# Gate scores from the unnormalised rows, another order of the raw weight places, and units 0 to 2 split earlier

**Profile.** How to read it: one execution, slowest core, us unless ns; L and a number is a source line. 1 busy time by engine, 2 the same in 40 slices (tenths; PEclk the granted TensorE clock), 3 DMA queues, 4 the chain that set the end, 5 groups by cost and what they waited for, 6 DMA issues and landing times.

```text
span 409.3 us, 5804 instructions; the slowest of 8 cores (398.6 to 409.3 us)
## 1 busy us (share of the span) xinstructions
PE 332.4 (81%) x2011; PEld 268.1 (66%) x2011; DVE 325.7 (80%) x587; ACT 253.3 (62%) x456; POOL 183.3 (45%) x146
## 2 busy tenths in 40 slices
PE   0499999299995588999314999889798989988994
PEld 0485998289894477846104887768577767766773
DVE  3698699999999999996996657497767968768843
ACT  1287266677765898871424356676777766767730
POOL 1443044500000002230593249678778777886840
PEclk9989999779999899978755799999999999999999
DMA  7937200000000038500654318999999999999901
GB/s 193 300 125 54 40 2 0 0 14 14 14 27 3 15 90 220 165 0 15 212 168 145 116 61 262 290 269 275 289 294 285 267 293 291 264 310 279 303 16 58
DMA packets 18644, 61.81 MB, mean 151 GB/s; under 512 B 4257, under 2 KB 6321, under 8 KB 18610
## 3 DMA queue, kind: packets, MB, share of 16 engines
q1 hardware_dynamic: 16498, 60.86, 49.7%
q0 software_dynamic: 2112, 0.52, 2.0%
HBM read 62.41 MB, written 0.54 MB: 154 GB/s over the span
## 4 chain that ended last, share of the span: by engine, by line
DVE 37%; DMA 23%; PE 18%; POOL 9%; issue 8%; ACT 4%; SPq 0%; DVEq 0%; ACTq 0%
DMA w_raw<-ffn_w 21%; POOL dn_lo L974 9%; DVE mask L522 6%; DVE mask L527 5%; DVE uvf L497 5%; DVE uvr L507 3%; DVE uvf L496 3%; PE bank L1425 3%; DVE uv L514 2%; DMA xall<-x 2%; PE bank L1173 2%; PE bank L1174 2%; PE bank L1175 2%; ACT dn_hi L1033 2%; PE bank L1251 2%
## 5 line engine op out<-in xcount | busy, mean ns | idle before, releaser
L974 POOL TENSOR_TENSOR dn_lo<-w_raw,dn_hi 128x512 fp32r<-128x512 f32 x64 | 134.4, 2110 | 58.4 <-ACT dn_hi L1033 58.0
L585 DVE TENSOR_TENSOR up_lo<-w_raw,up_hi 128x1024 fp32r<-128x1024 f32 x60 | 82.8, 1387 | 39.9 <-ACT dn_hi L1033 39.6
L1032 ACT CAST up_hi<-w_raw 128x1024 fp32r<-128x1024 f32 x64 | 67.4, 1053 | 41.7 <-DMA w_raw<-ffn_w 41.2
L1220 PE MATMUL bank<-uv,mask 128*128 128x198 bf16 x512 | 56.8, 259 | 20.0 <-DVE mask L527 11.1
L1016 ACT ACTIVATE mask<-s_bc,s_big 128x256 fp8e5<-128x256 f32 x160 | 67.2, 497 | 3.2 <-PE bank L1220 2.4
L1220 PEld LDWEIGHTS bank<-uv,mask 128*128 128x128 fp8e5 x512 | 47.0, 101 | 33.1 <-DVE sums L534 11.4
L1173 PE MATMUL bank<-up_hi,Xe_hi 128*128 128x512 f32 x128 | 52.0, 407 | 8.1 <-DVE up_lo L585 8.0
L1175 PE MATMUL bank<-up_hi,Xe_lo 128*128 128x512 f32 x128 | 50.8, 397 | 0.0
L1174 PE MATMUL bank<-up_lo,Xe_hi 128*128 128x512 f32 x128 | 50.7, 396 | 0.0
L955 POOL TENSOR_TENSOR av<-av,sums 128x264 f32<-128x264 f32 x2 | 1.5, 742 | 86.3 <-DVE sums L534 86.3
L1033 ACT CAST dn_hi<-w_raw 128x512 fp32r<-128x512 f32 x64 | 39.7, 620 | 0.0
(11 more groups left out here) (179 smaller groups left out, 685.1 us busy)
## 6 DMA issues: line engine op xcount, KB each, us to landing
w_raw<-ffn_w SPq DMA_DIRECT2D x64, 768.0 KB, 6.7
xall<-x SPq DMA_DIRECT2D x3, 1024.0 KB, 15.3
s_bc<-s_rows SPq DMA_DIRECT2D x16, 128.0 KB, 3.9
xall<-x SPq DMA_DIRECT2D x2, 512.0 KB, 5.7
w_seqT<-W_seqT SPq DMA_DIRECT2D x1, 1024.0 KB, 12.2
w_seq<-W_seq SPq DMA_DIRECT2D x1, 1024.0 KB, 17.9
w_out<-W_out SPq DMA_DIRECT2D x1, 1024.0 KB
adj<-adjT POOLq DMA_DIRECT2D x4, 128.0 KB, 5.2
```

The source lines that it names most:

```text
L585: nc.vector.tensor_tensor(ul, raw_at(u)[:, 0:WUP], uh.bitcast(F32), ALU.subtract).then_inc(up_lo_ok, 1)
L974: nc.gpsimd.tensor_tensor(dl, raw_at(u)[:, WUP:], dh.bitcast(F32), ALU.subtract).then_inc(dn_lo_ok, 1)
L1032: nc.scalar.copy(uh, raw_at(u)[:, 0:WUP])
L1220: last = mm(bank[h % 2][:, t * PARTS * Q2:(t + 1) * PARTS * Q2], mask[:, n % RING, k, t * P:(t + 1) * P], uv[:, j, h, :], start=(j == 0 an ...
```

**Timings so far.**

- time, median of 3 runs: 408.23 us (404.72 to 410.8)
- profiled execution: 411.06 us
- span of its slowest core (the others): 409.3 us (398.6 to 408.3)
- busy: PE, DVE, ACT, POOL: 332.4, 325.7, 253.3, 183.3 us
- DMA moved: 61.81 MB, mean 151 GB/s
- chain that ended last, by engine: DVE 37%, DMA 23%, PE 18%, POOL 9%

**Computes.**

```python
# layer 1: graph attention, 16 heads of 32, over a sparse adj (2048 x 2048)
x = x + elu(attention(layernorm(x), adj) @ W_out + b_out)          # called x2 below
# layer 2: mixture of 8 experts, 2 of them for each row
xn = layernorm(x2)
scores = xn @ Wg.T                        # (rows, 8)
top, idx = top_k(scores, 2);  gating = one_hot(idx) weighted by softmax(top)
y = sum_e gating[:, e] * ((silu(xn @ W1[e].T) * (xn @ W2[e].T)) @ W3[e].T)
out = x2 + y
```

**Patch.** The gate scores are formed from x2 itself, turned ahead of its norm, with gate weights whose mean over the 512 columns has been taken off (`wg_c`), and the difference of the two best scores is multiplied by the row's 1/deviation (`rs[:, 3]`) ahead of its exponential. `wg_c` is made beside the degrees, with four more small matmuls. xn is no longer turned, except in `all_rows`. Four of the up-weights' low parts were made by GpSimd, those of units 2 to 5; now it makes those of units 6 and 7. The splits of units 0 and 1 go ahead of the last sums on VectorE, that of unit 2 behind them, and GpSimd waits for the count of places before it goes on with unit 4. The raw places are used in another order, and units 3 and 4 are loaded ahead of the end of attention.

```diff
+RAW_OF = (0, 1, 2, 0, 1, 3, 2) + tuple((0, 1, 3, 2)[u % 4] for u in range(UN - 7))
+RAW_BEFORE = [max((v for v in range(u) if RAW_OF[v] == RAW_OF[u]), default=None) for u in range(UN)]
-ON_POOL = (2, 3, 4, 5)
+ON_POOL = (6, 7)
...
+                nc.vector.scalar_tensor_tensor(wg_c[:], bank[4][:, R:R + E].unsqueeze(1).broadcast_to([P, KT, E]), -1.0 / D,
+                                               wg[:], ALU.mult, ALU.add).then_inc(wg_ok, 1)
...
                 gstep(nc.vector.tensor_tensor(top[:, 2, :], top[:, 1, :], top[:, 0, :], ALU.subtract))
+                gstep(nc.vector.tensor_tensor(top[:, 2, :], top[:, 2, :], rs[:, 3, :], ALU.mult))
...
+            split_lo(0)
+            split_lo(1)
             for at in range(SLOTS, SLOTS + 8):
...
             combine(NG - 1, slice(HG - 1, HG))
-            split_lo(0)
-            split_lo(1)
+            split_lo(2)
             for k in range(RT):
                 x2(k)
             for k in range(RT):
                 second_norm(k)
+            split_lo(3)
+            select()
             xn_lows()
-            select()
             take_places()
             one_hot(0)
             one_hot(1)
             look_for_crowd()
-            split_lo(6)
+            split_lo(4)
             Xe_low(0)
+            split_lo(5)
             Xe_low(1)
             make_gates()
-            split_lo(7)
...
             def load_w(u):
-                sp.dma_start(raw_at(u), ffn_w[u]).then_inc(raw_in[u % RAW], 16)
+                if RAW_BEFORE[u] is not None:
+                    up_there(sp, RAW_BEFORE[u])
+                    down_there(sp, RAW_BEFORE[u])
+                sp.dma_start(raw_at(u), ffn_w[u]).then_inc(raw_in[RAW_OF[u]], 16)
...
+            load_w(3)
+            load_w(4)
+
             sp.wait_ge(batch_done, SLOTS)
             sp.wait_ge(av_ready, NG * RT)
-            load_w(3)
-            for u in range(RAW, UN):
-                up_there(sp, u - RAW)
-                down_there(sp, u - RAW)
+            for u in range(5, UN):
                 load_w(u)
...
             for k in range(RT):
+                if k == RT - 1:
+                    pool.wait_ge(x2_ok, X2_ALL * k + 1)
+                    split_lo(3)
                 pool.wait_ge(x2_ok, X2_ALL * (k + 1))
                 nc.gpsimd.tensor_tensor(rs[:, 1, k:k + 1], rs[:, 0, k:k + 1], minus_half[:, 0:1], ALU.pow).then_inc(rs_ok, 1)
-            for u in range(3, UN):
+            pool.wait_ge(gate_dve, PLACED)
+            for u in range(4, UN):
                 split_lo(u)
...
-            for u in range(2):
+            for u in range(3):
                 split_hi(u)
             keep_hidT(NG - 2)
-            split_hi(2)
             keep_hidT(NG - 1)
...
-            for u in range(3, 6):
-                split_hi(u)
+            split_hi(3)
             for k in range(RT):
-                act.wait_ge(XT_raw, k + 1)
-                nc.scalar.copy(xnT[:, :, k * P:(k + 1) * P],
-                               bank[4 + k][:].rearrange("p (k i) -> p k i", k=KT)).then_inc(xnT_ok, 1)
-            nc.scalar.copy(xn_hi[:], xn[:]).then_inc(xn_hi_ok, 1)
-            split_hi(6)
+                act.wait_ge(x2T_raw, k + 1)
+                nc.scalar.copy(x2T[:, :, k * P:(k + 1) * P],
+                               bank[4 + k][:].rearrange("p (k i) -> p k i", k=KT)).then_inc(x2T_ok, 1)
+            for k in range(RT):
+                act.wait_ge(xn_ok, XN_ALL * (k + 1))
+                nc.scalar.copy(xn_hi[:, k, :], xn[:, k, :]).then_inc(xn_hi_ok, 1)
+            split_hi(4)
             act.wait_ge(gate_dve, GATE_EXP)
             nc.scalar.activation(top[:, 2, :], top[:, 2, :], ACT.Exp).then_inc(gate_exp, 1)
+            split_hi(5)
+            Xe_high(0)
+            split_hi(6)
+            Xe_high(1)
             split_hi(7)
-            Xe_high(0)
-            Xe_high(1)
...
+            def turn_rows(k, rows, raw):
                 for q in range(KT):
-                    last = nc.tensor.transpose(bank[4 + k][:, q * P:(q + 1) * P], xn[:, k, q * P:(q + 1) * P], ident[:])
-                last.then_inc(XT_raw, 1)
-            pe.wait_ge(wg_in, 16)
-            for k in range(RT):
-                gate_scores(k)
+                    last = nc.tensor.transpose(bank[4 + k][:, q * P:(q + 1) * P], rows[:, k, q * P:(q + 1) * P], ident[:])
+                last.then_inc(raw, 1)
+
+            pe.wait_ge(x2_ok, 2)
+            turn_rows(0, acc, x2T_raw)
+            pe.wait_ge(wg_ok, 1)
+            gate_scores(0)
+            pe.wait_ge(x2_ok, X2_ALL + 2)
+            turn_rows(1, acc, x2T_raw)
+            gate_scores(1)
             count_places()
```

More of the change, by code:

```diff
@@ L71 @@
 AHEAD = 8
+RAW_OF = (0, 1, 2, 0, 1, 3, 2) + tuple((0, 1, 3, 2)[u % 4] for u in range(UN - 7))
+RAW_USE = [RAW_OF[:u + 1].count(RAW_OF[u]) for u in range(UN)]
+RAW_BEFORE = [max((v for v in range(u) if RAW_OF[v] == RAW_OF[u]), default=None) for u in range(UN)]
 PLACES = P
@@ L101, in build @@
         wg = keep("wg", [P, KT, E], F32)
+        wg_c = keep("wg_c", [P, KT, E], F32)
         minus_half = keep("minus_half", [P, QT], F32)
@@ L157, in build @@
         rs = keep("rs", [P, 4, RT], F32, S)
-        XH = keep("XH", [P, KT, R], F32R, S)
-        XL = keep("XL", [P, KT, R], F32R, S)
         act_s = keep("act_s", [P, 2, R], F32, S)
@@ L177, in build @@
         ohT = keep("ohT", [PLACES, OHT_RING, R], F32R, S)
+        U = ExitStack()
+        x2T = keep("x2T", [P, KT, R], F32, U)
+        XH = keep("XH", [P, KT, R], F32R, U)
+        XL = keep("XL", [P, KT, R], F32R, U)
+        U.close()
         Xe_hi = keep("Xe_hi", [P, 2, KT, EPG, PLACES], F32R, S)
@@ L282, in build @@
         XT_raw = sem("XT_raw")
-        xnT_ok = sem("xnT_ok")
+        x2T_raw = sem("x2T_raw")
+        x2T_ok = sem("x2T_ok")
+        wg_ok = sem("wg_ok")
         xn_hi_ok = sem("xn_hi_ok")
@@ L322, in build @@
         SEL = 13
-        GATE_EXP = 15
-        PLACED = 18
+        GATE_EXP = 16
+        PLACED = 19
         V32 = lambda ap: ap.bitcast(I32)
@@ L357, in raw_at @@
         def raw_at(u):
-            return (w_raw[:, 0], w_raw[:, 1], w_raw2[:], w_raw3[:])[u % RAW]
+            return (w_raw[:, 0], w_raw[:, 1], w_raw2[:], w_raw3[:])[RAW_OF[u]]
         def places(u):
@@ L395, in down_bank @@
             return bank[(4, 7)[e % 2]]
-        xnT = ez[:].rearrange("p t d -> p (t d)").rearrange("p (k i) -> p k i", k=KT)
         SU, SU_VAR = [0], [0] * NQ
@@ L618, in X_lows @@
                     o = slice(k * P, (k + 1) * P)
-                    nc.vector.tensor_tensor(XL[:, :, o], xnT[:, :, o], XH[:, :, o].bitcast(F32), ALU.subtract).then_inc(XL_ok, 1)
+                    nc.vector.tensor_tensor(XL[:, :, o], bank[4 + k][:].rearrange("p (k i) -> p k i", k=KT),
+                                            XH[:, :, o].bitcast(F32), ALU.subtract).then_inc(XL_ok, 1)
             G = [0]
@@ L673, in xn_lows @@
             def xn_lows():
-                dve.wait_ge(xn_hi_ok, 1)
+                dve.wait_ge(xn_hi_ok, RT)
                 nc.vector.tensor_tensor(xn_lo[:], xn[:], xn_hi[:].bitcast(F32), ALU.subtract).then_inc(xn_lo_ok, 1)
@@ L1024, in split_hi @@
             def split_hi(u, units=1):
-                act.wait_ge(raw_in[u % RAW], 16 * (u // RAW + 1))
+                act.wait_ge(raw_in[RAW_OF[u]], 16 * RAW_USE[u])
                 if u >= UPR:
@@ L1073, in all_rows @@
                 for k in range(RT):
-                    o = slice(k * P, (k + 1) * P)
-                    nc.scalar.copy(XH[:, :, o], xnT[:, :, o]).then_inc(XH_ok, 1)
+                    act.wait_ge(XT_raw, k + 1)
+                    nc.scalar.copy(XH[:, :, k * P:(k + 1) * P],
+                                   bank[4 + k][:].rearrange("p (k i) -> p k i", k=KT)).then_inc(XH_ok, 1)
                 for u in range(UN):
@@ L1207, in degrees @@
                 for j in range(NT):
-                    last = mm(bank[4][:, 0:R], ones_bf[:], adj[:, j, :], start=(j == 0), stop=(j == NT - 1))
+                    mm(bank[4][:, 0:R], ones_bf[:], adj[:, j, :], start=(j == 0), stop=(j == NT - 1))
+                pe.wait_ge(wg_in, 16)
+                for k in range(KT):
+                    last = mm(bank[4][:, R:R + E], ones[:], wg[:, k, :], start=(k == 0), stop=(k == KT - 1))
                 last.then_inc(deg_ready, 1)
@@ L1261, in gate_scores @@
             def gate_scores(t):
-                pe.wait_ge(xnT_ok, t + 1)
+                pe.wait_ge(x2T_ok, t + 1)
                 for k in range(KT):
-                    last = mm(bank[6][:, t * E:(t + 1) * E], xnT[:, k, t * P:(t + 1) * P], wg[:, k, :],
+                    last = mm(bank[6][:, t * E:(t + 1) * E], x2T[:, k, t * P:(t + 1) * P], wg_c[:, k, :],
                               start=(k == 0), stop=(k == KT - 1))
@@ L1376, in all_rows @@
             def all_rows():
+                pe.wait_ge(Xe_lo_ok, 2)
+                for k in range(RT):
+                    turn_rows(k, xn, XT_raw)
```

(10 more changed lines are left out.)

**Predicted.** The prediction took a serial chain from second norm to gather, leading to the load that opens the weight stream, as the bound. 12 us gained less 3.5 given back is 8.5 us: 408.2 becomes 399.5 us, range 394.5 to 404.5.

**After the run.** Faster: a run takes 1.6% less time than it did.

The changed kernel takes 401.26 us (median of 10, 399.6 to 403.35) against 408.23 us (median of 10). The ratio of the two is 0.9843, 95% interval [0.9815, 0.9871]: 1.57%, or 6.4 us, faster. The ratio compares executions in the same state of the chip, so it is not quite the quotient of the two medians. The time is inside the forecast range, and the change is within the 2% band.

What follows compares the result with a forecast made beforehand.

Steps and rivals of the forecast that it cites:

- the forecast range: Whole kernel: predicted time between 394.5 and 404.5 us.
- the 2% band: Whole kernel: a time within 2% of the kernel before, given a chance of 0.39.
- What bounds the kernel here: Second norm to gather: a serial chain binds; whatever reaches the load opening the weight stream, issued at 243.65 us, reaches the end.
- Selection some 13 us earlier, the place count and the first gather 12: From second norm to gather: scores from raw x2 start selection near 207, 13 us earlier; first gather 12 us earlier.
- The 1.8 us from the last division of the hidden rows: Hidden rows' last division, beside GpSimd's split of unit 2: should take about 0.2 instead of 2.05 us, saving 1.8 us.
- The low parts of xn: Behind selection, where they now stand: claimed to cost about 1 us.
- The first product 13 us behind the place count instead of 8.4: Behind the place count: six GpSimd splits hold VectorE's gate arithmetic and next one-hots, so the product comes about 13 us behind.
- Some 3.5 us reach the stream: Behind the place count: TensorE has the second pair to do meanwhile, so only some 3.5 us of delay reach the stream.
- The band that was thought likelier, faster by over 2%: Whole kernel: faster by over 2%, chance 0.57, against 0.39 for within 2%.
- The way to a slower kernel that was named: Weight stream: late splits of units 4 to 7 hold back next loads, losing 13 us or more: 410 us; slower by over 2%, 0.04.

**Why the prediction was right, and which terms were mis-sized.**

The main cause of the measured 6.4 us: the chain from x2 to the place count is shorter by 10.8 us (21.6 to 10.8 us, mean of the cores), because VectorE's norm steps no longer stand beside GpSimd's splits (8.0 us) and the scores no longer wait for the norm (3.5 us), less 0.7 us between selection and place count, where the low parts of xn and the multiplication by 1/deviation now stand; and 6.0 us of the gain are lost directly behind the place count, because six GpSimd splits now start there and four of them fall on the gate arithmetic of VectorE. With the scores put back on the normalised rows, both turned ahead of the scores, and all else of the change kept, the ratio to the kernel before was 0.9929 instead of 0.9843. With the gate arithmetic and the one-hots of the next two experts moved behind the second product, it was 0.9684, and the time 395.05 us.

- What bounds the kernel here: right. A serial chain leads to the first load that needs freed places, and the weights stream from there to the end. A chain 6.9 us shorter up to the split of unit 8 gave 6.4 us; with the gate steps moved it was 12.9 us shorter and gave 3.16%, or 12.9 us.
- Selection some 13 us earlier, the place count and the first gather 12: right in size. From the last mask to the place count the mean fell from 36.3 to 23.4 us, 12.9 us, 2.1 us of it in the stretch ahead of x2, where the cores differ (13.0 to 16.8 us before, 12.5 to 13.5 changed) for a reason that is not shown. On core 1, at full clock in both traces, it fell from 34.9 to 23.3 us, 11.6 us. That the mean came out near the sum is in part luck, as the next term shows.
- The 1.8 us from the last division of the hidden rows, which ran beside a GpSimd split: wrong as a saving at that place. The division did fall from 2.05 to 0.23 us, but the splits of units 0 and 1 now stand ahead of the last sums (2.35 us on core 1) and delay them. On core 1 the division ends 6.45 us behind the last mask before and 6.46 us after. What came of it is 0.5 us between the division and x2.
- The low parts of xn, which now stand behind the selection, were to cost about 1 us: selection to place count grew from 5.1 to 5.9 us, and was 5.7 in the run without the multiplication by 1/deviation.
- The first product 13 us behind the place count instead of 8.4: right in kind, 13.9 us measured. The gate steps ended one by one with GpSimd's splits, 6.8 us for six on the slowest core, against 1.2 us before the change and 1.4 us when they were moved.
- "Some 3.5 us reach the stream", as TensorE has the second pair to do while it waits for the first product: this step was mis-sized. It was 6.0 us. TensorE, which did not wait at this place before, waited 4.2 us on the slowest core, and then did most of the third pair at its low clock, which the estimate had left out. The waits and the timeline of TensorE in the changed kernel:

```profile
PE bank L1352 <- DVE act_g L731: 4.2, 1, 4.2
```

```profile
228.80 0.44 PE L1352 MATMUL bank<-ident,act_g 128*128 128x128 f32 x2 [4.19 <-DVE act_g L731]
229.00 0.47 PE L1196 MATMUL bank<-up_hi,Xe_hi 128*128 128x512 f32 x1
229.31 0.48 PE L1197 MATMUL bank<-up_lo,Xe_hi 128*128 128x512 f32 x1
229.59 0.63 PE L1198 MATMUL bank<-up_hi,Xe_lo 128*128 128x512 f32 x1
230.02 0.63 PE L1196 MATMUL bank<-up_hi,Xe_hi 128*128 128x512 f32 x1
...
232.58 0.54 PE L1196 MATMUL bank<-up_hi,Xe_hi 128*128 128x512 f32 x1
232.95 0.40 PE L1197 MATMUL bank<-up_lo,Xe_hi 128*128 128x512 f32 x1
```

Most of the pair's matmuls start 0.43 us apart, and 0.23 to 0.24 us apart again from 232.95 on. The stretches of the same two kernels, changed and with the gate steps moved; columns: us, busy time of PE, PEld, DVE, ACT, POOL, then the granted clock, DMA share and GB/s:

```profile
224.60:228.80 4.20, 0.01 (x1) 0.00 (x0) 3.41 (x9) 0.38 (x1) 1.74 (x2) 1.00 0.76 236
228.80:233.40 4.60, 4.60 (x14) 3.62 (x15) 0.70 (x2) 0.37 (x1) 0.00 (x0) 0.63 0.26 108
```

```profile
222.20:225.20 3.00, 3.00 (x16) 2.45 (x15) 2.21 (x10) 0.65 (x2) 1.57 (x2) 1.00 0.69 256
```

After 4.2 us of idleness the third pair takes 4.6 us, at a granted clock that averages 0.63 between its two levels, 1.2 and 2.4 GHz. Without the idleness it takes 3.0 us at 1.00. Wait and clock together are 4.2 + 1.6 = 5.8 us on this core, and 4.0 + 2.0 us in the mean of the eight, which is the give-back of 6.0 us. So the wait was near the 3.5 us forecast, and most of what was missing is the clock. The Trainium skill, page "TensorE: Matmul & The Clock Gate", section "What's actually happening", gives 1.2 GHz as the idle engine's clock. The trace agrees on the level, with 0.43 us from one matmul to the next against 0.23; on this core the clock reached it only when work had begun again.

The sum was thus 12 less 3.5 in the forecast and 12.9 less 6.0 in the trace. The forecast of 399.5 us was 1.8 us too low. The band that was thought likelier, faster by over 2%, was missed by that mis-sized term: with a give-back of 3.5 us the gain would have passed 8.2 us. The way to a slower kernel that was named, late splits that leave the stream with empty places, did not happen: with all six splits as late as in the changed kernel, but the gate steps moved, unit 8 was split 15.5 us behind the place count (15.7 in the kernel before the change).

Of the other parts of the change, the order of the raw places with the early loads of units 3 and 4 was undone alone: 0.9861 [0.981, 0.9912], which can't be told from the changed kernel's 0.9843 [0.9815, 0.9871]. The early splits of units 0 and 1 were not tried alone; by the trace of core 1 they cost before the last sums about what the freed division gives.

**What to carry to other kernels.**

When GpSimd is moved off one stretch of VectorE's small steps, look where its work goes: six tiny steps cost 6.8 us beside a queue of splits and 1.4 us beside almost none. A chain of small tensor operations should stand where GpSimd is quiet, or behind the first result that another engine waits for. When a wait of TensorE is added up, add what the work behind it costs at the low clock, here 1.6 to 2.6 us behind waits of 3.6 to 4.2.

**What the runs showed of the hardware that was not expected.**

On the slowest core of the changed kernel, core 6, TensorE's granted clock was still 1.00 in the 4.2 us in which it did nothing, and the first two matmuls of the pair behind them still followed at 0.31 and 0.28 us; only then did they go to 0.43. So the price of the pause fell on work that had already begun again. Over the eight cores the clock fell between 1.6 us before the matmuls began again and 0.7 us behind that. On cores 0, 3 and 7, where it fell within the pause, the third pair took 5.4 to 5.6 us; on the others it took 4.6.

Not every VectorE step waits for GpSimd. With a split of GpSimd under way (221.49 to 222.79) the reciprocal at 221.60 took 0.17 us, while the TENSOR_TENSOR behind it waited for the split's end. The products, which read one operand from PSUM, took 0.42 us beside a running split (222.78, in the run with the gate steps moved, the split from 222.48 to 223.78) as without one (225.90). This fits that the late splits held the stream up no longer once the gate steps and the next one-hots had been moved.
